# Slots of the spectral convolutions of the late half: both of a filter pair in one slot, every fourth slot

## The edit

The second convolution of a pair in the late half takes the position of the first (plus 0.01); the pair's mixing comes at three slots (plus 0.3) behind it. The step from pair to pair stays four slots, and the positions of the early half stay. The autoregressive products of the early half (`ar`) go from 135.45 to 134.46, the addition of the late half's sums (`out`) from 134.95 to 133.96. The mixing of a pair goes from 4.3 to 3.31 slots behind its first convolution.

```diff
 CONV_STEP = 2; LAST_CONV_STEP = 2.2
-CONV_AT = [AT_U + 5 + CONV_STEP * u for u in range(2 * NK)]
+CONV_AT = [AT_U + 5 + 2 * CONV_STEP * (u // 2) + 0.01 * (u % 2) for u in range(2 * NK)]
 CONV_AT += [max(CONV_AT[-1] + 2.5, NS + 0.5) + LAST_CONV_STEP * u for u in range(2 * NK)]
-AT_STU = dict(u=AT_U, uev=AT_U, res=AT_U + 4, resev=AT_U + 4, conv=CONV_AT, conved=CONV_AT, mix=[CONV_AT[m // 2 * 2 + 1] + 2 + MIX for m in range(4 * NK)],
-              ar=[AT_U + 4 + EARLY, CONV_AT[2 * NK - 1] + 3], out=[CONV_AT[2 * NK - 1] + 2.5, CONV_AT[4 * NK - 1] + 4])
+AT_STU = dict(u=AT_U, uev=AT_U, res=AT_U + 4, resev=AT_U + 4, conv=CONV_AT, conved=CONV_AT, mix=[CONV_AT[m // 2 * 2 + 1] + (3 if m < 2 * NK else 2) + MIX for m in range(4 * NK)],
+              ar=[AT_U + 4 + EARLY, CONV_AT[2 * NK - 1] + 4], out=[CONV_AT[2 * NK - 1] + 3.5, CONV_AT[4 * NK - 1] + 4])
```

## The program it belongs to

```python
# layer 2: additive attention, then experts; layer 3: linear attention, then the spectral filters
t = t + _L2_attn_ref(_ln_t(t), W, v)       # scores[i,j] = sum_d v[d] * tanh(Wi[j,d] + Wi[i,d])
...
def _stu_conv(phi, u, n):                  # 16 filters phi, plain and with the sign of every second time
    ...
def _compute_spectral(u, sigma, phi, Mpp, Mpm):
    U_plus, U_minus = _stu_conv(phi, u, PADDED_SL)
    s = sigma ** SIGMA_POW
    out = jnp.einsum('btkd,k,kde->bte', U_plus, s, Mpp)
    out = out + jnp.einsum('btkd,k,kde->bte', U_minus, s, Mpm)
    return out
...
for i, frac in enumerate((1, 2, 4, 8)):    # four branches, on all, half, a quarter, an eighth of the times
    si = _stu(x[:, :T // frac], sigma, phi, M_u[i], M_phi_plus[i], M_phi_minus[i])
```

## Baseline

| | before |
|---|---|
| time, median of 3 runs | 1682.9 us (1682.1 to 1683.56) |
| span of the profiled execution, slowest core | 1682.0 us |
| spans of the 8 cores | 1674.5 to 1682.0 us |
| PE busy | 1509.5 us, 90% |
| DVE busy | 1406.2 us, 84% |
| ACT busy | 1378.5 us, 82% |
| POOL busy | 170.2 us, 10% |
| granted TensorE clock, core of the page | 0.970 |

### Its profile

One profiled execution on the slowest core, in us unless ns is written; L12 is line 12 of the kernel. 1 busy time (PEld: TensorE's weight loads), 2 busy tenths in 40 slices (PEclk: granted clock), 3 DMA queues, 4 the chain that ended last, 5 costly groups with the idle time before them and its releaser, 6 DMA issues. The chain is left out here.

```text
span 1682.0 us, 37272 instructions; the slowest of 8 cores (1674.5 to 1682.0 us)
## 1 busy us (share of the span) xinstructions
PE 1509.5 (90%) x16116; PEld 956.6 (57%) x16116; DVE 1406.2 (84%) x2637; ACT 1378.5 (82%) x1091; POOL 170.2 (10%) x145
## 2 busy tenths in 40 slices
PE   5999999999999999994788888678889989997998
PEld 2575775564567757771233333233456557886888
DVE  7999999999999999979999899998979798453211
ACT  7999999999999999946999999899999886221223
POOL 2020000000000000002000000000014642221111
PEclk9999999999999999997999999898989999997999
DMA  4000000000000000001222221100001112331445
GB/s 116 2 2 2 2 2 2 2 2 2 2 2 2 2 2 2 2 1 33 57 59 63 77 76 38 36 1 1 2 23 53 52 39 59 99 110 40 124 121 148
DMA packets 71603, 61.22 MB, mean 36 GB/s; under 512 B 6664, under 2 KB 66192, under 8 KB 71440
## 3 DMA queue, kind: packets, MB, share of 16 engines
q1 hardware_dynamic: 71440, 58.83, 12.5%
HBM read 49.62 MB, written 9.19 MB: 35 GB/s over the span
## 5 line engine op out<-in xcount | busy, mean ns | idle before, releaser
L320 PE MATMUL c_acc<-c_ring,c_onehot 128*32 128x378 f32 (+3 forms) x8928 | 709.7, 479 | 14.3 <-DVE c_ring L602 7.9
L382 ACT ACTIVATE c_ring<-c_xn,c_w_neg 128x1458 f32<-128x1458 f32 (+2 forms) x466 | 687.2, 1576 | 25.5 <-PE c_acc L320 23.3
L610 DVE TENSOR_SCALAR c_ring<-c_xn,c_w 128x1458 f32<-128x1458 f32 (+2 forms) x650 | 597.5, 991 | 21.6 <-PE c_acc L320 20.7
L320 PEld LDWEIGHTS c_acc<-c_ring,c_onehot 128*32 128x32 f32 x8928 | 456.7, 110 | 266.5 <-issue 74.3
L1442 ACT ACTIVATE t_ring<-t_ring 128x2736 f32<-128x2736 f32 (+39 forms) x270 | 496.4, 1884 | 36.1 <-DVE t_ring L1787 32.4
L1787 DVE TENSOR_SCALAR t_ring<-proj 128x524 f32<-128x524 f32 (+55 forms) x1130 | 457.0, 477 | 19.5 <-PE t_psS L1317 16.7
L1317 PE MATMUL t_psS<-t_ring,vhot 128*32 128x144 f32 (+39 forms) x4608 | 316.4, 407 | 95.9 <-ACT t_ring L1442 60.6
L1317 PEld LDWEIGHTS t_psS<-t_ring,vhot 128*32 128x32 f32 x4608 | 120.4, 112 | 303.1 <-issue 149.9
L1425 ACT ACTIVATE t_filter_work<-t_psC,sg 128x392 f32<-128x392 f32 x128 | 74.7, 585 | 164.4 <-PE t_psC L1272 104.3
L1272 PE MATMUL t_psC<-t_toep_lo,t_U_hi 128*128 128x392 f32 (+1 forms) x320 | 115.8, 362 | 7.1 <-POOL t_toep_lo L1030 3.7
L1284 PE MATMUL t_psZ<-t_filter_work 128*128 128x98 f32 (+2 forms) x512 | 111.8, 362 | 9.5 <-ACT t_filter_work L1425 9.4
(11 more groups left out here) (358 smaller groups left out, 847.7 us busy)
## 6 DMA issues: line engine op xcount, KB each, us to landing
t_filter_work<-in_toep_dram SPq DMA_DIRECT2D x32, 393.0 KB, 3.4
t_filter_work<-mix_scratch SPq DMA_DIRECT2D x64, 192.0 KB, 2.5
mix_scratch<-t_filter_work SPq DMA_DIRECT2D x32, 256.0 KB, 2.4
t_filter_work<-in_toep_dram SPq DMA_DIRECT2D x32, 197.0 KB, 3.0
t_filter_work<-in_mp_dram SPq DMA_DIRECT2D x16, 256.0 KB, 3.4
t_filter_work<-in_mm_dram SPq DMA_DIRECT2D x16, 256.0 KB, 3.5
t_filter_work<-mix_scratch SPq DMA_DIRECT2D x64, 64.0 KB, 2.0
c_xin<-in_x_dram SPq DMA_DIRECT2D x1, 784.0 KB, 7.3
```

Source lines behind the costliest of these rows:

```text
L320: mm = pe.matmul(plane(acc[32 * g:32 * g + 32, ch, 0:HALF])[:, top - ROWS * h:end - ROWS * h, x0:x1], onehot[:, 31 - r:63 - r], ring[:, s ...
L382: act.activation(packed(ring[:, s % RING, g, :], where), window(xn, tap, where), ACT.Relu, bias=w0_neg[:, tap, 4 * r + g:4 * r + g + 1]).t ...
L610: dve.tensor_scalar(packed(ring[:, s % RING, g, :], inside(tap)), window(xn, tap, inside(tap)), w0[:, tap, 4 * r + g:4 * r + g + 1], 0.0, ...
```

## A guess before measuring

TensorE was taken to carry most of the stretch from 1260 to 1420 us, VectorE to limit it from about 1336 to 1370. Sum: 1682.9 - 3.7 (cast wait) + 1.4 (end of pass) = 1680.6 us, range 1674.5 to 1687.0.

## Measured

The edit cost 0.84% of the run time.

The changed kernel took 1693.84 us (median of 17 runs; before 1683.44 us in as many). The ratio is 1.0084, 95% interval 1.0060 to 1.0108: slower, where 1680.6 us was forecast, and outside the range of 1674.5 to 1687.0 us. The ratio leaves out the slowest executions but holds five of the changed kernel at 1707 to 1710 us, in which two or four cores had a lower granted clock; the nine in which none had have a median of 1692.2 us, 9.6 us above the 1682.6 us of before.

What follows compares the result with a forecast made beforehand.

Steps and rivals of the forecast that it cites:

- the place where the change acts: Whole kernel: the change touches only the second image's pass from its 70th slot on, about 1260 to 1420 us.
- the strongest way to slower: In the pass: earlier casts start as VectorE begins a long run; a second 3.7 us stall appears, first stays: 1688.0 us.
- The earlier release of GpSimd's cast: Second image's pass: a filter's cast may begin one convolution and two slots earlier, some 3.4 us.
- TensorE's wait of 3.7 us: Second image's pass: TensorE's wait for the cast's low part, 3.7 us in all, taken off the time in full.
- the prediction's own doubt: GpSimd's cast in the pass: it ends when VectorE pauses, not when it was released, so the gain is unsure.
- The mixing's wait for ScalarE: Second image's pass: seven waits for evictions, 7.8 us, should shrink; none counted, as most fall where VectorE sets the pace.
- The charge at the end of the pass: Pass end: last pair's mixing ahead of the last score slot, autoregressive products ahead of the last image's transposes; costs 1.4 us.

## Looking back

### Why the prediction was wrong

**The step that failed is the place where the change acts.** The prediction said that it touches only the second image's pass, from slot 70 on. But the table of positions also orders the last image's spectral layer, which runs after the pass, with no score slots between its parts. There a position is no longer a time, only a rank. Before, a pair's mixing ranked behind the next pair's first convolution; with the mixing 3.31 slots behind its pair and the next pair four slots behind, it ranks directly behind its own second convolution. TensorE then has nothing to do while ScalarE evicts that convolution. It idles 0.77 us at each such mixing, a pair takes 5.35 us in place of 4.46, and 15 pairs make 15 x 0.89 = 13.4 us (the last pair of the 16 had its mixing there before as well). On core 0 the time from the first image's store to the last one went from 136.1 to 149.4 us, 13.3 us more. This is the main cause of the measured outcome, and it is shown from both sides: the changed kernel with the last image's order put back took 1679.5 us, not 1693.8; the kernel before with that order alone changed took 1696.5 us, not 1683.5, a loss of 13.0 us. The term was missing from the sum, and from the strongest way to slower as well, which sought the loss in a second stall of the pass.

The Trainium skill, "TensorE: Matmul & The Clock Gate", section "Step-by-step: what each phase is for", says that matmuls stay in program order and that the hardware pulls only weight loads ahead. The trace agrees: the next pair's convolutions need nothing from that eviction, yet they stood behind the mixing for its 0.77 us.

**The earlier release of GpSimd's cast came, but it is not shown to be what removed the wait.** The prediction said that the cast of a filter would be released some 3.4 us earlier and that TensorE's wait of 3.7 us for it would go. Against VectorE's run beside it the cast was released 3.5 us earlier, and the wait went. But the prediction's own doubt, that such a cast ends when VectorE pauses and not by its release, was right: the cast ended at 1314.80 us before and at 1309.49 us after, each 0.7 us after VectorE's first pause, which came at 1314.10 and at 1308.79 us. A cast released at 1303.43 us, as before, would also have found VectorE without a pause until 1308.79 us. With the mixing alone one slot later and the release rule as before, VectorE paused at 1310.05 us, the cast ended at 1310.75 us, and the wait fell to 1.8 us. So the 3.7 us were gained by an earlier pause of VectorE, which the sum did not have; that the term came true is in part luck. What moved the pause stays open.

**The mixing's wait for ScalarE was misjudged.** The prediction counted none of its 7.8 us, since most of it falls where VectorE sets the pace. The largest wait, 4.65 us up to 1373.32 us, did fall where VectorE was busy throughout. But with only the mixing of all pairs but the last moved a slot later, the kernel took 5.2 us less, while this wait fell to 1.5 us and the one for GpSimd to 1.8 us; how the 5.2 us divide between the two is not shown. And the prediction took the earlier position for the better one, because the eviction stands behind a tanh only one slot ahead. The wait did shrink, from 7.8 to 4.1 us, but with the mixing, the autoregressive products and the addition back at their old positions and the convolutions still paired it is gone, and that kernel took 1674.8 us.

**The charge at the end of the pass is not settled.** It was 1.4 us for the last mixing and the autoregressive products ahead of the last image's transposes. From the last score matmul to the first image's store the median core took 123.1 us after and 121.6 before, 1.5 us more. But with the same pass and the last image's order put back it took 121.5 us. Nearly every core of these three kernels has either 121.4 to 121.6 or 123.0 to 123.2 us there, so the runs neither confirm nor refute the term.

**The sum.** The pass was forecast to give 2.3 us (3.7 less 1.4). The change in the pass alone gave 4.0 us, ratio 0.9978 (0.9966 to 0.9989), so the pass gained more than forecast, and not by the terms of the sum. Forecast for the whole kernel was the time of a change made to half of it.

### What to carry to other kernels

A schedule given by numbered positions means something only while there is work in every slot. Find every place where the same table is used, and read the bare order there: where the fillers are gone, a consumer must not stand directly behind its producer if another engine has to pass the data on. Keep one independent piece of work between them; here one convolution of 1.5 us hides an eviction of 0.59 us and its two hand-overs.

And when a wait looks hidden because another engine sets the pace, move its position by itself before counting it as nothing.

### What the runs showed of the hardware

**A hand-over through ScalarE costs more than its instruction.** From the modelled end of the last convolution matmul (1567.93 + 0.17 = 1568.10 us) to the mixing's start (1568.87 us) are 0.77 us, for an eviction of 0.59 us.

**Granted clock.** In six of 17 executions of the changed kernel two or four cores were slower together by about 18 us, at a lower granted clock. In the profiled one, the rows of cores 5, 7 and 6 (cores 5 and 7 first in the stretch ahead of the last image's spectral layer, then cores 5 and 6 in the layer) are:

```profile
1520.00:1545.00 25.00, 14.77 (x56) 11.71 (x57) 7.13 (x12) 3.95 (x7) 3.91 (x4) 0.67 0.19 56
```

```profile
1520.00:1545.00 25.00, 13.49 (x65) 11.11 (x65) 9.72 (x27) 3.95 (x7) 3.91 (x4) 0.75 0.19 54
```

```profile
1550.00:1680.00 130.00, 118.51 (x719) 109.11 (x717) 21.34 (x29) 34.70 (x59) 18.38 (x28) 1.00 0.45 121
```

```profile
1550.00:1680.00 130.00, 117.74 (x603) 105.54 (x602) 20.03 (x26) 29.31 (x50) 17.15 (x25) 0.81 0.41 100
```

TensorE was busy 14.77 and 13.49 of 25 us ahead of the layer, at a mean granted clock of 0.67 and 0.75, which lies between its two levels (0.5 is 1.2 GHz, 1.0 is 2.4 GHz). Core 5 then had the full clock, and cores 6 and 7 stayed at 0.81 to the end, with the same program and a busy time of 117.74 us against 118.51. It is not what made the kernel slower, since executions without it took 1691 to 1694 us. What brought it on stays open.

**GpSimd beside VectorE.** The same cast took 0.84 us in the last image, and 11.37 and 9.72 us beside VectorE runs in which 30 and 25 instructions started between its release and its getting through, each before the one ahead of it had ended. Both times it ended 0.7 us after the run's end or its first gap, a gap of 0.03 us in the second case. Then it was VectorE's turn to be held up: behind that gap, instructions that had taken 0.44 us took 0.90, 2.03, 1.00 and 2.07 us while GpSimd worked. The Trainium skill, "SBUF — State Buffer", section "Who interferes with whom", says that a VectorE instruction in a two-port mode, which `tensor_scalar` can enter, and one of GpSimd contend for a shared port pair: the first to issue has it for the whole instruction, and the other blocks. The trace agrees that each blocks the other, but here the cast was kept out by 30 and 25 VectorE instructions in a row, not by one.
